# Counting the tiles ahead of each tile by matmul instead of running additions, and slot selection with 128 rows

**Profiler page.** The page is one execution under the profiler, slowest core; times in us unless marked ns, Lnnn a source line. Parts: engine busy times, 40 slices in busy tenths (PEclk is TensorE's granted clock), DMA queues, the critical chain, the costliest instruction groups (busy, mean ns, idle before and its releaser), DMA issues.

```text
span 1161.9 us, 23466 instructions
## 1 busy us (share of the span) xinstructions
PE 910.1 (78%) x6186; PEld 808.2 (70%) x6186; DVE 834.4 (72%) x2036; ACT 680.4 (59%) x1282; POOL 686.5 (59%) x936
## 2 busy tenths in 40 slices
PE   4888788688764399999999999999999999910000
PEld 4666676576653299999999999999999999910000
DVE  3367777677685688787878787878787877527775
ACT  0267767666776266666666666666666666514343
POOL 0145756655667436666666666666666666436554
PEclk9899998898898599999999999999999999965555
DMA  8358668758596389999999999999999999689999
GB/s 296 109 200 304 238 229 309 259 196 312 194 324 244 108 264 280 272 282 273 284 275 281 274 280 275 278 274 285 275 280 275 279 271 289 128 215 405 407 407 351
DMA packets 123960, 313.17 MB, mean 270 GB/s; under 512 B 21776, under 2 KB 22928, under 8 KB 114704
## 3 DMA queue, kind: packets, MB, share of 16 engines
q1 hardware_dynamic: 95248, 241.40, 59.7%
q0 software_dynamic: 28672, 71.32, 25.9%
HBM read 208.28 MB, written 104.40 MB: 269 GB/s over the span
## 4 chain that ended last, share of the span: by engine, by line
PE 63%; POOL 10%; DVE 10%; issue 5%; DMA 5%; ACT 3%; SPq 2%; POOLq 0%; DVEq 0%; ACTq 0%
PE bank L665 32%; PE bank L681 15%; PE bank L641 5%; PE bank L573 2%; POOL before_all L1263 2%; PE bank L602 2%; PE bank L527 2%; DMA out<-x_sb 2%; ACT x_sb L1176 2%; DMA w_gu<-running_sum_odd 2%; DVE oT L785 2%; POOL f_shift L1326 2%; POOL c_rstd L1217 1%; POOL f_rstd L1323 1%; DVE l_left L855 1%
## 5 line engine op out<-in xcount | busy, mean ns | idle before, releaser
L665 PE MATMUL bank<-xgT_lo,gu_hi 128*128 128x256 f32 x1024 | 296.4, 289 | 0.0
L665 PE MATMUL bank<-xgT_hi,gu_lo 128*128 128x256 f32 x1024 | 290.7, 284 | 0.0
L665 PE MATMUL bank<-xgT_hi,gu_hi 128*128 128x256 f32 x1024 | 290.6, 284 | 0.0
L665 PEld LDWEIGHTS bank<-xgT_lo,gu_hi 128*128 128x128 f32 x1024 | 197.0, 192 | 5.4
L665 PEld LDWEIGHTS bank<-xgT_hi,gu_lo 128*128 128x128 f32 x1024 | 197.5, 193 | 2.4
L665 PEld LDWEIGHTS bank<-xgT_hi,gu_hi 128*128 128x128 f32 x1024 | 197.1, 192 | 0.0
L1275 POOL DMA_INDIRECT xg<-token_table,rows_get x128 | 140.7, 1099 | 70.9 <-issue 42.7
L1107 ACT CAST xgT_hi<-bank 128x512 fp32r<-128x512 f32 x128 | 69.0, 589 | 187.8 <-PE bank L641 187.8
L926 DVE TENSOR_TENSOR gu_lo<-w_gu,gu_hi 128x2048 fp32r<-128x2048 f32 x64 | 146.8, 2293 | 37.2 <-ACT gu_hi L1113 30.7
L1285 POOL DMA_INDIRECT running_sum_odd<-x_sb,rows_put x64 | 122.5, 1915 | 41.6 <-issue 31.6
L1113 ACT CAST gu_hi<-w_gu 128x2048 fp32r<-128x2048 f32 x64 | 122.7, 1917 | 0.0
(11 more groups left out here) (163 smaller groups left out, 2142.9 us busy)
## 6 DMA issues: line engine op xcount, KB each, us to landing
w_gu<-w_experts SPq DMA_DIRECT2D x64, 1024.0 KB, 6.1
w_dn<-w_experts SPq DMA_DIRECT2D x64, 512.0 KB, 6.9
xT_sb<-xT SPq DMA_DIRECT2D x8, 2048.0 KB, 10.3
x_sb<-x SPq DMA_DIRECT2D x64, 256.0 KB, 3.7
running_sum_odd<-zero_rows SPq DMA_DIRECT2D x16, 1024.0 KB, 5.3
token_table<-x_sb SPq DMA_DIRECT2D x64, 256.0 KB, 2.1
running_sum<-x_sb SPq DMA_DIRECT2D x64, 256.0 KB, 2.6
x_sb<-running_sum SPq DMA_DIRECT2D x32, 512.0 KB, 7.8
```

What stands on the lines that cost most here:

```text
L665: last = nc.tensor.matmul(bank[2 + 4 * r + u][:, CAP * f:CAP * (f + 1)], w[:, r, at:at + P], t[:, r, k, :], start=(k == 0 and i == 0), sto ...
```

**Timings so far.**

| what | value |
|---|---|
| median of 3 runs | 1163.94 us (1161.82 to 1164.68) |
| profiled execution, its own time | 1163.65 us |
| its span | 1161.9 us |
| mean granted TensorE clock | 0.902 |
| PE busy | 910.1 us (78%) |
| DVE busy | 834.4 us (72%) |
| ACT (ScalarE) busy | 680.4 us (59%) |
| POOL (GpSimd) busy | 686.5 us (59%) |

**Task.**

```python
probs = jax.nn.softmax(logits, axis=-1)
top_w, top_i = jax.lax.top_k(probs, K)                  # K = 8
onehot = jax.nn.one_hot(top_i.reshape(-1), E)           # E = 64
pos = jnp.sum(jnp.cumsum(onehot, axis=0) * onehot, axis=-1) - 1
valid = pos < C                                         # C = 256
...
h = silu(xg @ w_gate) * (xg @ w_up)
y = h @ w_down
...
```

**Modification.**

`before_all` and its 63 additions go. For each pair of experts a one-column matmul of `chosen_all` with ones gives the tokens in each of its 2 x 64 tiles (`sums_of`); a matmul with a triangle of ones within each half (`earlier_h`) adds up those of the earlier tiles (`earlier_of`); ScalarE writes `left_at = CAP - earlier`. All this is done once, between the stages: three columns, then the other 29. `rows_of` becomes one matmul, and the offset comes in by `left_at` as the bias of ScalarE's read. `list_rows` has for each expert of the pair 128 rows, of which the other expert's 64 are zeros, so `select` contracts over 128 rows instead of 64 and writes one bank instead of two. ScalarE makes three operations for each list instead of two, DVE two fewer.

```diff
+            def sums_of(first, end, at):
+                for n in range(first, end):
+                    last = nc.tensor.matmul(bank[at][:, n:n + 1],
+                                            chosen_all[:, 2 * n:2 * n + 2, :].rearrange("p e t -> p (e t)"), one_h[:, :],
+                                            start=True, stop=True)
+                last.then_inc(S("list_sums_ps"), 1)
+
+            def earlier_of(first, end, at):
+                nc.tensor.matmul(bank[at][:, first:end], earlier_h[:, :], tile_sum[:, first:end],
+                                 start=True, stop=True).then_inc(S("list_sums_ps"), 1)
...
-                nc.tensor.matmul(rows, chosen_all[:, two, :].rearrange("p e t -> p (e t)"), upto_h[:, :],
-                                 start=True, stop=False)
-                nc.tensor.matmul(rows, before_all[:, two, :].rearrange("p e t -> p (e t)"), ones_h[:, :],
-                                 start=False, stop=True).then_inc(S("list_rows_ps"), 1)
+                nc.tensor.matmul(bank[at][:, 0:LROW], chosen_all[:, two, :].rearrange("p e t -> p (e t)"), upto_h[:, :],
+                                 start=True, stop=True).then_inc(S("list_rows_ps"), 1)
...
-                        last = nc.tensor.matmul(bank[at[r]][:, P * h:P * (h + 1)], in_tile[part, b, P * h:P * (h + 1)],
-                                                list_rows[part, b, 2:2 + P], start=True, stop=True)
+                        c = HALVES * r + h
+                        last = nc.tensor.matmul(bank[at][:, P * c:P * (c + 1)], in_tile[:, b, P * h:P * (h + 1)],
+                                                list_rows[:, b, r, 2:2 + P], start=True, stop=True)
...
             pe.wait_ge(S("chosen_done"), PAIRS)
-            pe.wait_ge(S("before_done"), ALL_TILES - 1)
+            sums_of(0, 3, 0)
             for n in range(3):
                 rows_of(n, (2, 6, 4)[n])
+            sums_of(3, E // 2, 1)
+            pe.wait_ge(S("list_summed"), 1)
+            earlier_of(0, 3, 0)
             for n in range(3):
-                select(n, n, ((2, 3), (6, 7), (4, 5))[n])
+                select(n, n, (3, 7, 5)[n])
+            pe.wait_ge(S("list_summed"), 3)
+            earlier_of(3, E // 2, 1)
+            pe.wait_ge(S("list_summed"), 4)
             tokens_in(0, 0)
...
-                nc.scalar.activation(list_rows[:, b, 0:LROW], bank[at][:, 0:LROW], ACT.Relu, bias=cap_f, scale=-1.0)
-                nc.scalar.copy(list_ends[:, b, :], bank[at][:, 0:2]).then_inc(S("list_read"), 1)
+                left = left_at[:, bass.ds(n, 1)]
+                for r in range(2):
+                    part = slice(ALL_TILES * r, ALL_TILES * (r + 1))
+                    nc.scalar.activation(list_rows[part, b, r, 0:LROW], bank[at][part, 0:LROW], ACT.Relu,
+                                         bias=left_at[part, bass.ds(n, 1)], scale=-1.0)
+                nc.scalar.activation(list_ends[:, b, :], bank[at][:, 0:2], ACT.Identity, bias=left, scale=-1.0
+                                     ).then_inc(S("list_read"), 1)
+
+            def sums_in(first, end, at, n):
+                act.wait_ge(S("list_sums_ps"), n)
+                nc.scalar.copy(tile_sum[:, first:end], bank[at][:, first:end]).then_inc(S("list_summed"), 1)
+
+            def left_in(first, end, at, n):
+                act.wait_ge(S("list_sums_ps"), n)
+                nc.scalar.activation(left_at[:, first:end], bank[at][:, first:end], ACT.Identity, bias=cap_f, scale=-1.0
+                                     ).then_inc(S("list_summed"), 1)
+
+            sums_in(0, 3, 0, 1)
+            left_in(0, 3, 0, 3)
+            act.wait_ge(S("list_summed"), 2)
             for n in range(3):
                 rows_in(n, n, (2, 6, 4)[n])
+            sums_in(3, E // 2, 1, 2)
+            left_in(3, E // 2, 1, 4)
...
-                    if m == 7 and live(p - 1):
-                        wait(pool, "chosen_done", 1, p - 1, 1)
-                        for s in range(TILES):
-                            if isinstance(p, int) and p == PAIRS and s == TILES - 1:
-                                continue
-                            wait(pool, "before_done", TILES, p - 1, s)
-                            nc.gpsimd.tensor_tensor(before_all[:, :, bass.ds((p - 1) * TILES + (s + 1), 1)],
-                                                    before_all[:, :, bass.ds((p - 1) * TILES + s, 1)],
-                                                    chosen_all[:, :, bass.ds((p - 1) * TILES + s, 1)], ALU.add
-                                                    ).then_inc(S("before_done"), 1)
```

More of the change, by code:

```diff
@@ L113, in attention_router_moe @@
         upto_h = sb("upto_h", [P, LROW], BF16)
-        ones_h = sb("ones_h", [P, LROW], BF16)
+        one_h = sb("one_h", [P, 1], BF16)
         ramp_h = sb("ramp_h", [P, CAP], BF16)
@@ L121, in attention_router_moe @@
         chosen_all = sb("chosen_all", [P, E, ALL_TILES], BF16)
-        before_all = sb("before_all", [P, E, ALL_TILES], BF16)
-        list_rows = sb("list_rows", [P, 3, LROW + 1], BF16)
+        tile_sum = sb("tile_sum", [P, E // 2], BF16)
+        left_at = sb("left_at", [P, E // 2])
+        earlier_h = sb("earlier_h", [P, P], BF16)
+        list_rows = sb("list_rows", [P, 3, 2, LROW + 1], BF16)
         list_ends = sb("list_ends", [P, 3, 2])
@@ L217, in attention_router_moe @@
         l_left = sb1("l_left", [P, TILES, E])
-        ramp_f = sb1("ramp_f", [P, HALVES, P])
+        ramp_f = sb1("ramp_f", [P, HALVES + 1, P])
         zeros = l_left[:, :, :].rearrange("p t e -> p (t e)")
@@ L232, in attention_router_moe @@
         for name in (
-            "before_done", "list_counted", "list_from", "list_placed", "list_read", "list_rows_ps", "list_set", "list_sel_ps",
+            "list_sums_ps", "list_summed", "list_counted", "list_from", "list_placed", "list_read", "list_rows_ps", "list_set", "list_sel_ps",
             "listed", "added0", "added1", "bias_loaded", "c_norm_done", "c_rstd_done",
@@ L370, in _ @@
                 load_x(0, m)
-            sp.dma_start(ramp_f[:, :, :], const[5:7, :, :].rearrange("c p n -> p c n")).then_inc(S("route_loaded"), 16)
+            sp.dma_start(ramp_f[:, :, :], const[5:8, :, :].rearrange("c p n -> p c n")).then_inc(S("route_loaded"), 16)
             sp.wait_ge(S("zeros_ready"), 1)
@@ L507, in _ @@
             pe.wait_ge(S("const_loaded"), 16 * CONST_LOADS)
-            pe.wait_ge(S("const_done"), 5)
+            pe.wait_ge(S("const_done"), 7)
             def body(p):
@@ L608, in _ @@
             rounds(pe, body)
+            def sums_of(first, end, at):
[7 more added lines that the diff above has]
+                                 start=True, stop=True).then_inc(S("list_sums_ps"), 1)
             def rows_of(n, at):
                 two = bass.ds(n * 2, 2)
-                rows = bank[at][:, 0:LROW]
-                nc.tensor.matmul(rows, chosen_all[:, two, :].rearrange("p e t -> p (e t)"), upto_h[:, :],
-                                 start=True, stop=False)
-                nc.tensor.matmul(rows, before_all[:, two, :].rearrange("p e t -> p (e t)"), ones_h[:, :],
-                                 start=False, stop=True).then_inc(S("list_rows_ps"), 1)
+                nc.tensor.matmul(bank[at][:, 0:LROW], chosen_all[:, two, :].rearrange("p e t -> p (e t)"), upto_h[:, :],
+                                 start=True, stop=True).then_inc(S("list_rows_ps"), 1)
             def select(n, b, at):
@@ L622, in select @@
                 for r in range(2):
-                    part = slice(ALL_TILES * r, ALL_TILES * (r + 1))
                     for h in range(HALVES):
-                        last = nc.tensor.matmul(bank[at[r]][:, P * h:P * (h + 1)], in_tile[part, b, P * h:P * (h + 1)],
-                                                list_rows[part, b, 2:2 + P], start=True, stop=True)
+                        c = HALVES * r + h
+                        last = nc.tensor.matmul(bank[at][:, P * c:P * (c + 1)], in_tile[:, b, P * h:P * (h + 1)],
+                                                list_rows[:, b, r, 2:2 + P], start=True, stop=True)
                 last.then_inc(S("list_sel_ps"), 1)
@@ L659, in up @@
                             wait(pe, "xg_lo_done", 4, g, 6)
-                            select(g + 3, 0, (0, 1))
+                            select(g + 3, 0, 1)
                     for f in range(KF):
@@ L713, in _ @@
             nc.vector.memset(zero_rows[:, :], 0.0).then_inc(S("zeros_ready"), 1)
-            nc.vector.memset(before_all[:, :, 0], 0.0)
+            nc.vector.memset(list_rows[:, :, :, :], 0.0).then_inc(S("const_done"), 1)
             nc.vector.memset(upto_h[:, 0:1], 0.0)
             nc.vector.memset(upto_h[:, 1:2], 1.0)
-            nc.vector.memset(ones_h[:, :], 1.0)
+            nc.vector.memset(one_h[:, :], 1.0)
             nc.vector.memset(eps_add[:, :], EPS)
@@ L762, in _ @@
             nc.vector.tensor_copy(upto_h[:, 2:LROW], const_f[:, 2, 0:P - 1]).then_inc(S("const_done"), 1)
```

(33 more changed lines are left out.)

**After the run.** The edit saved 1.3% of the run time.

| | before | changed |
|---|---|---|
| median, first comparison (4 runs each) | 1163.13 us | 1146.51 us (1146.27 to 1153.89) |
| ratio, 95% interval | | 0.9866 [0.9827, 0.9905] |
| median, second comparison (7 and 4 runs) | 1163.33 us | 1146.61 us (1146.52 to 1146.85) |
| ratio, 95% interval | | 0.9859 [0.9843, 0.9876] |

The kernel is 16.6 to 16.7 us faster, 1.4%. The profiled execution of the first comparison is the odd one out with 1153.89 us (span 1152.1); the other three stand at 1146.3 to 1146.6, and one more, outside the comparison, at 1144.79. A second profile of the changed kernel (span 1144.9, its own time 1146.68 us) shows a usual execution.

The account below looks back on a forecast made before the run. The prediction took GpSimd's additions to lie on the attention rounds' chain of waits and TensorE to bound the expert stage. It summed 14 + 3.5 + 0 + 1, about 18 us off 1163.9, to 1146 us, range 1136 to 1158.

Parts of the forecast that it names:

- Two us a round, 14 us in seven rounds: Attention rounds: removing eight GpSimd additions from the chain (6.5 us) gains 2 us a round, bounds 1 to 3, 14 us.
- The drained round, 3.5 us: Last attention round, nothing overlapping: eight additions take about 4.7 us on the chain, of which 3.5 us counted as gain.
- Nothing won between the stages: Before the first list: the last seven additions, 4.2 us, give way to new count work of about 4.1 us; gain 0.
- The expert stage, 1 us: Expert stage, bound by TensorE: one matmul fewer a pair of experts saves 0.05 us, 29 times, near 1 us.
- The way to the other side: Rival: DVE, TensorE and ScalarE exchange holds rounds, no gain; slower weight loads, late first list; 1166.5 us; no separate chance.
- The late first list of that rival: Between the stages: weight loads at 0.152 us and extra ScalarE work delay the first list by 2 to 3 us.

**Why the prediction was right in its sum, and where its steps missed.**

The main cause: GpSimd takes its instructions in order, and eight running additions of 0.5 to 1 us stood at the end of every round ahead of the small layer-norm and gate steps for which ScalarE and TensorE waited. With only these additions put back into the changed kernel, in a tile that nobody reads, it took 1157.46 us instead of 1146.61: 10.85 of the 16.7 us. With the same additions one at a time in the steps of the following round it took 1150.35 us, so it is mostly their position in a row that costs. Another 4.6 us came in the expert stage, where the lists are made with one matmul fewer and with 128 instead of 64 rows.

- **Two us a round, 14 us in seven rounds.** The mechanism was right: the others feel only a part of the 6.5 us that GpSimd spends on eight additions, since its next large step, the gate addition `l_raw`, then waits for ScalarE's `o_gate`. Measured are 10.5 us over the five full rounds, 2.1 us each on average, and 0.2 us in the short round behind them. So the average for a full round was good, and the count was not: five rounds gained, not seven. There are eight rows of additions: six act between the first and the seventh write of `chosen_all`, the seventh in the drained round, the eighth behind the last write. The prediction counted seven rounds, the drained one and the last seven additions, one row too many; and the sixth row cost nothing, since with the additions alone put back that round took 30.82 us, without them 31.49. The average of 2.1 hides gains of 0.7 to 4.4 us a round, and that it came out at the 2 forecast was in part luck: the round whose mean granted clock stayed at 0.92 gained only 0.7 us, and the clock was not in the forecast.
- **The drained round, 3.5 us.** It gave 2.15 (19.87 to 17.72 us), and with the additions put back 19.84. The assumption that nothing overlaps there was wrong: with the additions gone, the chain behind the seventh write runs for 4.7 us over DVE, TensorE and ScalarE (352.40 to 357.06 us) before GpSimd's next small step `y_negmean`, where before it ran for 5.3 us over the additions (362.65 to 367.92). One tile's small steps, 1.5 us, also went off the chain.
- **Nothing won between the stages.** Nearly true (0.3 us), but not for the reason given. The new count by matmul was put at 33 weight loads of 0.10 us, 3.3 us, and with two ScalarE operations at 4.1 us, against 4.2 us for the last seven additions; a load's duration is not the distance between two. 32 sums, three row matmuls and the triangle took 1.37 us. From the last `chosen_all` to the first gather the kernel took 7.42 us instead of 9.58. This was given back: from the first gather to the second expert's tokens it took 10.65 us instead of 8.79, since a gather of tokens took 3.04 us instead of 1.02. The last section says how.
- **The expert stage, 1 us.** One matmul fewer was put at 0.05 us, 29 times; that is 1.45 us and was written as near 1. The stage gave 4.6 us: this is the term of the sum that was most mis-sized in proportion. A pair of experts went from 19.34 to 19.19 us. The step of the pair that holds `rows_of` lost 0.04 to 0.05 us, as forecast for the one matmul fewer. The one that holds the selection lost 0.11 us, and that was not in the sum at all: four matmuls with 64 rows stood in a stream of 128-row matmuls. With the selection over 64 rows (and the two banks that go with it) alone put back the step took 9.80 us instead of 9.68 and the expert stage 3.0 us more.
- **The clock was not in the sum.** The prediction took the rounds as fixed by waits. Without the additions a full round took 38.5, 39.85 or about 41.0 us with the same instructions, depending on a dip of the granted clock from 1.00 to 0.50 behind the hole in which TensorE waits. Of the nine executions of the changed kernel one took 1153.89 us; it had long dips in all five full rounds and won only 2.5 us there against the kernel before, at nearly the same clock (0.92 in each against 0.88 to 0.92), where a usual one won 10.5. With 48 small matmuls a round put into TensorE's holes the clock mostly stayed up, with the additions and without, and the additions cost 8.9 us instead of 10.85 (8.4 instead of 10.4 in the five full rounds). So about 2 us of what the additions cost is their effect on the clock; for whole kernels that difference is not clear of the scatter.
- **The way to the other side** (the rounds are held by the exchange between DVE, TensorE and ScalarE and win nothing) did not come as a whole: the additions alone, put back, brought the five full rounds back to within 0.1 us of the old ones, so it was they that held them. It came in part: the execution with long dips won 0.5 us a round, because without the additions TensorE's own work, at the granted clock, holds the round. The late first list of that rival did not come either: the first gather started 2.2 us sooner after the last `chosen_all`.

So 1146 us was met because too much was forecast for the rounds and the drained round (17.5 us, 12.8 measured) and too little for the expert stage (1 us, 4.6 measured), which nearly made up for each other. The cause was forecast; that the sum came out so close is luck.

**What to carry to other kernels.**

Look at what stands behind a cheap piece of work in an in-order queue, and count its length in a row: eight additions in one place cost 10.85 us here, the same spread over the steps 3.7. In a stage bound by TensorE keep small side matmuls in the shape of the stream around them, zeros included: here 64 rows of zeros cost nothing that was seen, and four 64-row matmuls in the stream cost 0.12 us each time. Where TensorE waits in each round, look at the granted clock behind the hole: once other waits are gone it decides how much of the gain is had. Cheap matmuls in the hole took another 5 us or so off the changed kernel (1146.61 to 1141.39 us, with executions from 1138.57 to 1143.76).

**What the runs showed of the hardware.**

A gather on GpSimd was held by a DVE subtraction. In the changed kernel DVE finishes the lists earlier, and its 2.29 us subtraction `gu_lo` starts ahead of the third gather. Usual execution, timeline:

```profile
380.95 2.29 DVE L941 TENSOR_TENSOR gu_lo<-w_gu,gu_hi 128x2048 fp32r<-128x2048 f32 x1
381.09 3.04 POOL L1298 DMA_INDIRECT xg<-token_table,rows_get  x1 [0.30 <-issue]
```

With the 64-row selection, where DVE has two operations more in each list, the subtraction comes behind the third gather and falls on the fourth alone:

```profile
379.92 1.02 POOL L1302 DMA_INDIRECT xg<-token_table,rows_get  x1 [0.30 <-issue]
...
380.05 2.29 DVE L945 TENSOR_TENSOR gu_lo<-w_gu,gu_hi 128x2048 fp32r<-128x2048 f32 x1
381.25 1.99 POOL L1302 DMA_INDIRECT xg<-token_table,rows_get  x1 [0.30 <-issue]
```

Each time the gather ends 0.9 us behind the subtraction (384.13 against 383.24, and 383.24 against 382.34), whenever it began. The kernel before has the second order, with 1.02 and 1.99 us. So the fourth gather begins 2 us later in the changed kernel, and most of the 2.2 us that the first list had won is gone.

The rule holds in all eight traces of this case. Each has three gathers that begin while such a subtraction runs; these 24 took 1.99 to 3.06 us and ended 0.89 to 0.93 us behind it. The gathers without one running at their start took 1.01 to 1.31 us, also where a subtraction began during them, and the subtraction took its 2.29 to 2.31 us in either order. When the selection alone was put back to 64 rows, the order of before came back with it, and from the eighth write of `chosen_all` to the first expert matmul the kernel took 18.56 us instead of 20.28. The order was not set by an edit of its own, and why a gather waits is not shown by a trace. The Trainium skill, "SBUF — State Buffer", "SBUF: two separate sides", says that DVE and GpSimd share a port pair as an exclusive lock, which a DVE operation with two SBUF inputs takes only against a GpSimd operation that reads SBUF, and that the one that starts first keeps it for the whole instruction. The subtraction has two inputs in SBUF and the gather reads its row numbers `rows_get` there; the late ends of these gathers agree, but no subtraction that began second was seen to wait.
